# Causal attention with a routed feed-forward on one core: the last chunk's first two groups of heads worked with 512 queries at once

### What does this kernel compute?

```
x = x + attention(layernorm(x))          # causal, 16 heads of 8, rotary positions, then @ w_out
x = x + ffn(layernorm(x))                # base_W, base_b + shared low rank (R = 16)
                                         # + 6 routed experts (R = 16), the best 2 by softmax of the logits
scores = einsum('bhqd,bhkd->bhqk', q, k) * scale, masked to k <= q
attn   = softmax(scores);  out = einsum('bhqk,bhkd->bhqd', attn, v)
```

### What does the change do?

The last chunk (tiles 12 to 15) was two pieces of two tiles, each with all four groups. Now groups 0 and 1 are worked in a piece of all four tiles (29 units for each group: 26 full ones, two that hold the diagonal's ends, one in the middle, all of 1024 columns), and groups 2 and 3 in two pieces of two tiles as before (14 and 16 units for each group, one of each being a half unit of 512 columns). The chunk has 118 units instead of 120. Normalising goes group by group for tiles 12 to 15, into a third place of `att`. The jobs are dealt over the new stretches: the rest of the feed-forward of tiles 4 to 7 and all of that of tiles 8 to 11 in the piece of 58 units, C1 and C2 in the next 28, and the eleven jobs of tiles 12 and 13 in the last 32 (before: 64). The passes of the one exponential on VectorE have new places, and three jobs of the third chunk moved by one unit.

```diff
--- before.py
+++ after.py
@@ -89,7 +89,9 @@
 
 
 PREPS = ((0, 2), (2, 2), (4, 4), (8, 4), (12, 4))
-PIECES = ((0, 2), (2, 2), (4, 4), (8, 4), (12, 2), (14, 2))
+PIECES = ((0, 2), (2, 2), (4, 4), (8, 4), (12, 4), (12, 2), (14, 2))
+PIECE_GROUPS = (range(NG), range(NG), range(NG), range(NG), (0, 1), (2, 3), (2, 3))
+GROUPS = [(i, g) for i, groups in enumerate(PIECE_GROUPS) for g in groups]
 FINISHES = ((0, 4), (4, 4), (8, 4), (12, 2), (14, 2))
 NPREP, NPIECE, NFINISH = len(PREPS), len(PIECES), len(FINISHES)
 NEW_PREP = {next(i for i, (at, n) in enumerate(PIECES) if at + n > t0): p for p, (t0, _) in enumerate(PREPS)}
@@ -134,7 +136,7 @@
     units, blocks = [], []
     for i, (t0, tiles) in enumerate(PIECES):
         of_piece = []
-        for g in range(NG):
+        for g in PIECE_GROUPS[i]:
             end = (i, g) == (NPIECE - 1, NG - 1)
             work = group_work(t0, tiles, end, GROUPS_BY_DVE.get((i, g)))
             if end:
@@ -167,7 +169,7 @@
 BUFFER = {u: n % NPB for n, u in enumerate(UNITS_BY_ACT)}
 LAST_IN_BUFFER = {u: UNITS_BY_ACT[n - NPB] for n, u in enumerate(UNITS_BY_ACT) if n >= NPB}
 PASS_TABLE = {
-    (3, 3): (0, 0, 1, 3, 8, 9, 10, 10, 10),
+    (3, 3): (0, 0, 1, 1, 4, 9, 9, 10, 12),
 }
 AFTER_TABLE = {
     (3, 3): 16,
@@ -258,22 +260,25 @@
 ROWS_BY_POOL = 2
 
 
-FINISH_CUTS = (5, 7)
+FINISH_CUTS = (5,)
+ATT_AT = (0, 1, 0, 1, 2)
 ORDER = (
     [(name, 1) for name in FIRST_KEPT],
     [(name, 2) for name in SECOND],
     [(name, 3) for name in LATER],
     [(name, 4) for name in LATER] + [(name, 0) for name in FINISH] + [(name, 1) for name in FINISH[:FINISH_CUTS[0]]],
-    [(name, 1) for name in FINISH[FINISH_CUTS[0]:]] + [(name, 2) for name in FINISH[:FINISH_CUTS[1]]],
-    [("C1", 4), ("C2", 4)] + [(name, 2) for name in FINISH[FINISH_CUTS[1]:]] + [(name, 3) for name in FINISH],
+    [(name, 1) for name in FINISH[FINISH_CUTS[0]:]] + [(name, 2) for name in FINISH],
+    [("C1", 4), ("C2", 4)],
+    [(name, 3) for name in FINISH],
 )
 PLACES = (
     (0, 0, 2, 2, 2),
     (0, 1, 1, 3, 6, 6, 7, 11, 15, 15),
     (6, 9, 10, 11, 12, 18, 22, 23, 25, 30, 34, 37, 40),
-    (0, 0, 0, 8, 11, 17, 26, 34, 34, 34, 35, 37, 40, 45, 47, 53, 53, 53, 57, 59, 62, 65, 68, 72, 73, 78, 83, 83, 83),
-    (5, 9, 10, 17, 18, 25, 31, 35, 41, 42, 45, 46, 51),
-    (0, 5, 13, 13, 13, 21, 21, 28, 28, 35, 35, 37, 45, 46, 51, 53, 55),
+    (0, 0, 0, 8, 11, 17, 26, 34, 34, 34, 35, 37, 40, 45, 47, 52, 52, 54, 57, 59, 62, 65, 68, 72, 73, 78, 83, 83, 83),
+    (4, 8, 11, 14, 17, 21, 24, 25, 29, 31, 31, 34, 38, 41, 46, 50, 54),
+    (5, 9),
+    (5, 6, 8, 10, 12, 14, 16, 22, 22, 26, 29),
 )
 
 
@@ -379,7 +384,7 @@
         va = sb("va", [P, NT, H, DH + 1])
         pbuf = sb("pbuf", [P, NPB, 2 * CH])
         oq = sb("oq", [P, NG, TQ, SQ])
-        att = sb("att", [P, 2, TQ, NG, DH])
+        att = sb("att", [P, 3, TQ, NG, DH])
 
         xn = sb("xn", [P, 2, TC, D])
         xnT = sb("xnT", [P, 2, CH])
@@ -932,14 +937,15 @@
                     ins = normal_row(nc.vector, dst[:, t, :], 0, t, tile + t)
                 then(ins)
 
-            def normalise(f, groups, blocks):
-
-                heads = oq[:, groups, blocks, :]
+            def normalise(f, groups, blocks, first=0):
+
+                mine = slice(first + blocks.start, first + blocks.stop)
+                heads = oq[:, groups, mine, :]
                 shape = [P, groups.stop - groups.start, blocks.stop - blocks.start, DH]
-                then(nc.vector.reciprocal(rec[:, groups, blocks], heads[:, :, :, DH]))
-                then(nc.vector.tensor_tensor(att[:, f % 2, blocks, groups, :].rearrange("p b g d -> p g b d"),
+                then(nc.vector.reciprocal(rec[:, groups, mine], heads[:, :, :, DH]))
+                then(nc.vector.tensor_tensor(att[:, ATT_AT[f], blocks, groups, :].rearrange("p b g d -> p g b d"),
                                              heads[:, :, :, 0:DH],
-                                             rec[:, groups, blocks].unsqueeze(3).broadcast_to(shape), ALU.mult))
+                                             rec[:, groups, mine].unsqueeze(3).broadcast_to(shape), ALU.mult))
 
             def evacuate(block_index):
 
@@ -947,16 +953,22 @@
                 i, g = b["i"], b["g"]
                 f = FINISH_OF[i]
                 tile, nt = PIECES[i]
-                first = (tile - FINISHES[f][0]) * P // SQ
+                chunk_at = FINISHES[f][0] if f < NFINISH - 2 else FINISHES[NFINISH - 2][0]
+                first = (tile - chunk_at) * P // SQ
                 mine = slice(first, first + nt * P // SQ)
                 dve.wait_ge(block_done, ISSUED[block_index] + 1)
                 nc.vector.transpose(oq[:, g, mine, :].rearrange("p b r -> p (b r)"),
                                     po[:, output(i, g, 0, nt * P)]).then_inc(o_free, 1)
-                dve.wait_ge(o_free, i * NG + g + 1)
+                dve.wait_ge(o_free, GROUPS.index((i, g)) + 1)
                 if block_index == TIE_BLOCK:
                     then(nc.vector.tensor_scalar(tie_first[:, :, :], low[:, :, :], TIE, None, ALU.mult))
-                if f == NFINISH - 1:
-                    normalise(f, slice(g, g + 1), mine)
+                if tile >= FINISHES[NFINISH - 2][0]:
+                    for part in range(NFINISH - 2, NFINISH):
+                        t0, tiles = FINISHES[part]
+                        own = range(max(t0, tile), min(t0 + tiles, tile + nt))
+                        if own:
+                            at = (t0 - chunk_at) * P // SQ
+                            normalise(part, slice(g, g + 1), slice(0, tiles * P // SQ), at)
                 elif g == NG - 1 and tile + nt == sum(FINISHES[f]):
                     normalise(f, slice(0, NG), slice(0, FINISHES[f][1] * P // SQ))
 
@@ -1086,7 +1098,7 @@
                     set_flag(c, product)
                 elif name == "A":
                     then(nc.vector.transpose(feat[:, 0:nt * P],
-                                             att[:, c % 2, 0:nt * P // SQ, :, :].rearrange("p b g d -> p (b g d)")))
+                                             att[:, ATT_AT[c], 0:nt * P // SQ, :, :].rearrange("p b g d -> p (b g d)")))
                 elif name == "O":
                     then(nc.vector.tensor_tensor(xs[:, tiles, :], by_tile, xs[:, tiles, :], ALU.add))
                 elif name == "M1":
@@ -1159,7 +1171,7 @@
                 wide = nt * P
                 scale = rstd[:, 0, :]
                 nc.vector.transpose(feat[:, 0:wide],
-                                    att[:, f % 2, 0:wide // SQ, :, :].rearrange("p b g d -> p (b g d)")).then_inc(end_turned, 1)
+                                    att[:, ATT_AT[f], 0:wide // SQ, :, :].rearrange("p b g d -> p (b g d)")).then_inc(end_turned, 1)
                 dve.wait_ge(ffn_in, 16 * 6)
                 dve.wait_ge(end_raw, 1)
                 dve.wait_ge(end_scale, 1)
@@ -1376,12 +1388,12 @@
                 else:
                     pe.wait_ge(exp_ready, EXPS_THROUGH[last_unit])
                 if blk["first"]:
-                    group = i * NG + g
+                    group = GROUPS.index((i, g))
                     pe.wait_ge(v_ready, 2)
                     if group and not second_of_two(i, g):
                         pe.wait_ge(o_free, group)
                 elif blk["last"] and second_of_two(i, g):
-                    pe.wait_ge(o_free, i * NG + g)
+                    pe.wait_ge(o_free, GROUPS.index((i, g)))
                 terms = value_terms(blk)
                 for m, (kt, q0, n, sources) in enumerate(terms):
                     for j, (u, at) in enumerate(sources):
```

### What does the profiler show before the change?

The page is one execution under the profiler, slowest core; times in us unless marked ns, Lnnn a source line. Parts: engine busy times, 40 slices in busy tenths (PEclk is TensorE's granted clock), DMA queues, the critical chain, the costliest instruction groups (busy, mean ns, idle before and its releaser), DMA issues.

```text
span 290.2 us, 7549 instructions
## 1 busy us (share of the span) xinstructions
PE 275.2 (95%) x3009; PEld 105.9 (37%) x3011; DVE 148.8 (51%) x415; ACT 270.0 (93%) x313; POOL 68.3 (24%) x142
## 2 busy tenths in 40 slices
PE   7978989999999999999999999999999999999996
PEld 3744332222132222132234334454344445434454
DVE  6876957686142376534367976410621612515114
ACT  8778899899999999999998999999999999999952
POOL 3646465423404013030040040201103010103003
PEclk9999999999999999999999999999999999999999
DMA  6444443004520000000000540001000001000000
GB/s 197 123 108 105 127 112 112 2 1 110 151 68 2 5 0 2 0 2 0 2 0 2 162 130 3 2 3 38 0 3 3 2 2 36 2 2 2 21 0 18
DMA packets 15832, 12.08 MB, mean 42 GB/s; under 512 B 2145, under 2 KB 14802, under 8 KB 15794
## 3 DMA queue, kind: packets, MB, share of 16 engines
q1 hardware_dynamic: 15026, 10.90, 13.5%
q0 software_dynamic: 192, 0.39, 0.5%
q10 hardware_dynamic: 576, 0.26, 0.3%
HBM read 4.21 MB, written 1.05 MB: 18 GB/s over the span
## 4 chain that ended last, share of the span: by engine, by line
PE 50%; ACT 26%; issue 15%; DVE 7%; ACTq 0%; DVEq 0%
ACT pbuf L874 25%; PE po L1388 23%; PE ps L1360 14%; PE ps L1528 2%; PE pm L1404 1%; PE pm L1398 1%; PE pm L1458 1%; PE pm L1410 1%; PE pm L1466 1%; PE ps L1404 1%; DVE rest L973 1%; PE pm L1452 1%; DVE rot L980 1%; DVE xn L573 1%; PE pm L1462 1%
## 5 line engine op out<-in xcount | busy, mean ns | idle before, releaser
L874 ACT ACTIVATE pbuf<-ps 128x1024 f32<-128x1024 f32 (+1 forms) x279 | 252.6, 1077 | 6.7 <-PE ps L1360 5.7
L1388 PE MATMUL po<-pbuf,va 128*9 128x256 f32 (+3 forms) x1792 | 143.4, 425 | 0.8 <-DVE oq L953 0.5
L1360 PE MATMUL ps<-qst,kst 64*128 64x256 bf16 (+3 forms) x892 | 96.4, 297 | 6.2 <-ACT pbuf L874 2.7
L788 POOL TENSOR_SCALAR_AFFINE_SELECT pbuf<-pbuf 128x256 f32<-128x256 f32 (+1 forms) x104 | 49.5, 500 | 190.0 <-ACT pbuf L874 188.1
L1360 PEld LDWEIGHTS ps<-qst,kst 64*128 64x128 bf16 x892 | 30.7, 94 | 104.4 <-ACT pbuf L874 78.6
L1388 PEld LDWEIGHTS po<-pbuf,va 128*9 128x9 f32 x1792 | 35.3, 89 | 54.4 <-issue 31.7
L953 DVE STREAM_TRANSPOSE oq<-po 128x256 f32<-128x256 f32 (+1 forms) x24 | 12.9, 539 | 54.4 <-PE po L1388 54.1
L973 DVE TENSOR_TENSOR rest<-pm,sinT 32x512 f32<-32x512 f32 x16 | 11.0, 687 | 0.3
L1103 DVE TENSOR_TENSOR lg<-pm,rbias 128x24 f32<-128x24 f32 (+1 forms) x4 | 0.7, 180 | 15.1 <-PE pm L1458 15.1
L1404 PE MATMUL ps<-xnT,wqkv 128*128 128x256 f32 (+1 forms) x24 | 7.9, 458 | 0.0
L1121 DVE TENSOR_TENSOR xs<-pm,xs 128x512 f32<-128x512 f32 (+1 forms) x4 | 2.5, 624 | 10.5 <-PE pm L1466 10.5
(11 more groups left out here) (193 smaller groups left out, 209.2 us busy)
## 6 DMA issues: line engine op xcount, KB each, us to landing
qst<-parts SPq DMA_DIRECT2D x18, 128.0 KB, 2.5
kst<-parts SPq DMA_DIRECT2D x18, 128.0 KB, 2.7
xs<-x_dram SPq DMA_DIRECT2D x4, 256.0 KB, 3.5
cosT<-rope_c_dram SPq DMA_DIRECT2D x3, 256.0 KB, 3.9
sinT<-rope_s_dram SPq DMA_DIRECT2D x3, 256.0 KB, 4.2
out_dram<-xs SPq DMA_DIRECT2D x3, 256.0 KB, 2.3
kst<-parts SPq DMA_DIRECT2D x8, 64.0 KB, 2.2
qst<-parts SPq DMA_DIRECT2D x7, 64.0 KB, 2.4
```

The costliest lines, as they stand in the source:

```text
L788: ins = nc.gpsimd.affine_select(out=edge, in_=edge, compare_op=ALU.is_ge, fill=0.0, base=0, pattern=[[0, edge.shape[1]], [1, P]], channel_ ...
L874: nc.scalar.activation(probs[:, :, 0:width], ps[:, SLOT[u], :, 0:width], ACT.Exp, scale=SCALE).then_inc(exp_ready, 1)
L1360: ins = nc.tensor.matmul(ps[:, SLOT[u], e, place:place + n], side(kst, e)[:, g * 2 + pair, key:key + P], side(qst, e)[:, g * 2 + pair, q:q ...
L1388: ins = nc.tensor.matmul(po[32 * j:32 * j + DH + 1, output(i, g, q0, n)], va[:, kt, g * GH + j, :], probabilities(u)[:, at:at + n], start= ...
```

### How fast was the old version?

| | before |
|---|---|
| median of 3 runs | 292.51 us (292.24 to 292.63) |
| profiled execution, its own time | 292.11 us |
| its span in the profile | 290.2 us |
| PE busy | 275.2 us (95%) |
| ACT busy | 270.0 us (93%) |
| DVE busy | 148.8 us (51%) |
| POOL busy | 68.3 us (24%) |
| exponentials on ACT, line 874 | 279, 252.6 us, mean of one 1077 ns |
| matmuls by the values, line 1388 | 1792, 143.4 us |
| matmuls of the scores, line 1360 | 892, 96.4 us |

### What did the forecast say?

ScalarE was taken to bound the last chunk; fewer exponentials at the 512-query pace would save 0.4 to 1.5 us, taken as 0.9 us, with nothing added elsewhere: 291.6 us from 292.51 us, range 290.4 to 292.9 us.

### What happened to the run time?

Slower: a run takes 0.87% more time than it did.

The changed kernel takes 294.87 us (median of 3 runs, 294.65 to 295.3) against 292.51 us: a ratio of 1.0087, 95% interval 1.0067 to 1.0106, so slower by 2.4 us. Its profiled execution has a span of 292.9 us against 290.2 us; TensorE's granted clock is 0.999 of full speed, as before (0.998). The kernel before was timed again beside the experiments, with medians of 292.92 us (9 runs) and 292.94 us (19 runs); its spans there had a median of 290.5 and 290.6 us, against 293.1 us over the three runs of the changed kernel. So the loss is 2.4 us by the medians timed together and 2.5 to 2.6 us by the spans.

The account below looks back on a forecast made before the run.

Parts of the forecast that it names:

- ScalarE bounds the stretch: From 168 us on, ScalarE's 115 exponentials had 1.1 us of idle time before them; TensorE's weight loads waited 19.2 us for ScalarE.
- TensorE's savings come out of slack, only the exponentials count: Groups 0 and 1: half as many, twice as long matmuls save nothing; only the exponentials' number and pace count.
- Two exponentials fewer, 0.4 us or more saved: Groups 0 and 1: 58 full exponentials replace 56 full and 4 half; 54.2 us instead of 54.62 us, 0.4 us saved.
- 0.934 us for each 512-query exponential as in the third chunk, and better with thinner jobs: Groups 0 and 1: 0.934 us each as in the third chunk; at 0.915 us, 53.1 us together, 1.5 us saved.
- Groups 2 and 3 and the tail stay as they are, nothing is added there: Groups 2 and 3 keep their units, the tail behind the last exponential stays; nothing added.
- The denser jobs may put short waits before ScalarE and eat a part: Eleven jobs of tiles 12 and 13 in 32 units instead of 64 may make ScalarE wait, eating part of the gain.
- the way to the other side: 512-query groups at 0.94 us per exponential take the whole gain, denser jobs cost more: 293.4 us; slower had chance 0.15.
- another microsecond: Last 32 units: the denser jobs hold TensorE, and with it ScalarE, for this much more, in the 293.4 us case.
- the 0.9 us saved: Whole kernel: the saving taken, between 0.4 us at 0.934 us and 1.5 us at 0.915 us for each exponential.

### Why was the prediction wrong?

In this part a unit is one filling of a PSUM slot with scores and its exponential on ScalarE (1024 columns, or 512 in a half unit); the jobs are the other work, placed between units: O is the output projection, X a transpose, R the router's product, U another transpose, F the feed-forward's last products, C1 and C2 products of weights for the tail. A stall is what the step from the end of one exponential to the end of the next has over 917 ns (490 ns in a half unit).

The main cause of the slowdown, 294.87 us against 292.51 us, is the new dealing of the jobs, not the 512-query groups. The eleven jobs of tiles 12 and 13 were moved from the last 64 units of the chunk into the last 32; in the kernel before, with nothing else changed, this move alone took the time from 292.92 to 294.69 us. Both kernels without these and the other feed-forward jobs of the last chunk take the same time, 289.93 us with the 512-query groups and 289.80 us without. With the changed kernel's dealing kept and all groups put back in halves the time was 295.97 us, not below the changed kernel's 294.87 us. In terms of the trace the change cost 0.80 us of stalls in the chunk's first 86 units, 0.99 us of stalls in its last 32 and 0.85 us behind the last exponential, and gave 0.13 us back.

- "ScalarE bounds the stretch": right. Undisturbed, one full exponential ends 917 ns after the other in either form, and both forms reach this pace. But the 1.1 us of idle time that was read for the kernel before is too little: by the steps its last chunk had 2.63 us of stalls.
- "TensorE's savings come out of slack, only the exponentials count": half right, and the half that was missing decides. TensorE has slack, but little: in the undisturbed 512-query stretch a pair of units keeps it 1.83 us, the time of two exponentials, of which it waits 0.3 us; with nothing to wait for it does a pair in about 1.52 us. The matmuls of the two forms are equally long in sum, so twice as long matmuls gave no slack. TensorE in the changed kernel, undisturbed:

```profile
180.63 1.05 PE L1400 MATMUL po<-pbuf,va 128*9 128x512 f32 x8
181.60 0.92 PE L1372 MATMUL ps<-qst,kst 64*128 64x512 bf16 x4
```

  The 0.92 us of the scores has the wait for ScalarE in it; behind a job they take 0.60 us, as the following rows show, around F and then O in the 512-query stretch:

```profile
189.34 1.16 PE L1410 MATMUL pm<-wbase,feat 128*128 128x128 f32 x8
190.33 1.06 PE L1478 MATMUL pm<-wup,lowT 113*128 113x128 f32 x8
191.32 0.39 PE L1372 MATMUL ps<-qst,kst 64*128 64x512 bf16 x2
...
192.62 0.60 PE L1372 MATMUL ps<-qst,kst 64*128 64x512 bf16 x4
...
194.45 1.16 PE L1464 MATMUL pm<-wout,feat 128*128 128x128 f32 x8
```

  F's two parts (189.34 to 191.39 us) hold TensorE for 2.0 us. The scores lead ScalarE by three PSUM slots at most, so it ran dry (0.51 and 0.27 us in its timeline), and O came four units behind F, before TensorE had caught up: another 0.56 us of stalls. Before, the two stood ten units apart, and O's stall was 0.04 us. With the same distances and the groups in halves O again had 0.6 us, so this is the dealing too.
- "Two exponentials fewer, 0.4 us or more saved": the term was mis-sized. The four half exponentials that went cost 0.49 us each, two full ones that came 0.917 us each: 4 x 0.49 - 2 x 0.917 = 0.13 us. The Trainium skill states in "ScalarE: Activation LUTs", section "What ACT_TABLE_LOAD costs", that an ACTIVATE with immediate operands takes 186 ns and 0.833 ns for each element of a row, and that successive ones overlap by about 93 ns. By that, an estimate, a full one would step by 946 ns and a half one by 520 ns, and the change would give 0.19 us. The trace has the slope, (917 - 490) / 512 = 0.834 ns, and some 30 ns less of the fixed part; the measured steps decide.
- "0.934 us for each 512-query exponential as in the third chunk, and better with thinner jobs": wrong. The two 512-query groups took 56.27 us between evacuations, 0.970 us for each of 58, where 53.1 to 54.2 us was expected and 54.62 us was the time before. The third chunk's three groups of 58.86 us have 1.09 us of stalls in them, 0.017 us for each of 63, which is all that 0.934 us has over 0.917 us; and the jobs were not thinner in the new stretch, which has 3.39 us of stalls, 0.058 us for each unit. It holds seventeen jobs in 58 units, nine of them products of four tiles, against seven such products in the first 56 units before. The first 86 units of the chunk have 3.35 us of stalls (a few steps are a little under 917 ns, hence less than 3.39 us) against 2.55 us in the 88 before.
- "Groups 2 and 3 and the tail stay as they are, nothing is added there": this is the step that failed most. It put the cost of the denser jobs at nothing in the sum, and the runs showed 1.84 us in its place. Their units stayed, but their last 32 took 28.16 us instead of 26.39 us. 0.99 us of it are stalls of ScalarE, nearly all at the router product R, whose logits the exponential of the gates waits for. With X and R one unit earlier this stall fell from 0.97 to 0.48 us. Another part of it falls together with GpSimd's masks: VectorE's last operation on the logits took 0.54 us in the changed kernel, during a mask, and 0.17 us before, with none; no run separates the two. The other 0.85 us is the end (between evacuations the two come to 1.77 us). TensorE before, F's last part and the last blocks of value matmuls:

```profile
270.52 0.61 PE L1466 MATMUL pm<-wup,lowT 113*128 113x128 f32 x4
...
277.42 2.78 PE L1388 MATMUL po<-pbuf,va 128*9 128x256 f32 x48
```

  and in the changed kernel, F's two parts and the same last blocks:

```profile
277.42 0.71 PE L1410 MATMUL pm<-wbase,feat 128*128 128x128 f32 x4
277.97 0.61 PE L1478 MATMUL pm<-wup,lowT 113*128 113x128 f32 x4
...
280.14 2.78 PE L1400 MATMUL po<-pbuf,va 128*9 128x256 f32 x48
```

  F used to end 6 us ahead of the last value matmuls. Now it ends 1.6 us ahead of them, and they run until 282.92 us although the last exponential was done at 281.27 us. Without U and F of these tiles the evacuation came 0.93 us behind the last exponential again, not 1.79 us.
- "The denser jobs may put short waits before ScalarE and eat a part", and in the way to the other side, "another microsecond": named, but sized at 1 us where the last 32 units and the end cost 1.84 us and the first 86 another 0.80 us. And it was coupled to a slow 512-query form, which the runs without jobs do not show: the dealing by itself turned the sign. The forecast of 291.6 us was 3.3 us too low; by the trace, which gives 3.4 us, 1.84 us of that is the last 32 units and the end, 0.80 us the stalls of the first 86 units, and 0.77 us the part of the 0.9 us saved that was not there.

What stays open: how the 0.80 us of the first 86 units comes about. By the stalls' places, O of tiles 8 to 11 has 0.5 us more than before, F of tiles 8 to 11 0.3 us more, R of tiles 4 to 7 0.3 us more, and C1 has its 0.27 us no longer; none of these was moved alone. The new places of the passes on VectorE were not tried alone either; the third chunk, where they stand, takes as long as before. A variant that has the 512-query groups with a sparser dealing was not tried.

### What carries over to other kernels?

Where one engine paces and another feeds it from a few slots, price side work by the slack of the feeding engine in the units around it. Here that was 0.3 us in each two units of 1.83 us, so a product of 2.0 us needs some thirteen units to be paid back, an estimate from these numbers. The next product of 1.1 us cost 0.56 us of stalls four units behind it, and 0.04 us ten units behind it, presumably because the feeding engine's lead of three slots takes up a part. A product near the end leaves no units to pay it back: here it cost 0.85 us. A change of tiling that forces the side work into fewer units has to be costed by its stalls first; its own saving can be as small as 0.1 us. To get a pace, take the steps between the ends of successive instructions in an undisturbed stretch, not a stage's mean, which has the stage's stalls in it.

### What did the runs show of the hardware?

The exponential's step was 917 ns for 1024 columns and 490 ns for 512, constant within some 6 ns through two 512-query groups and the halves alike, while single instructions are listed with a mean of 1122 ns: the durations overlap, the steps don't. The same stall came back to the hundredth of a microsecond in other programs with the same jobs in the same units (0.96, 0.97, 0.97 and 0.97 us at R of tiles 12 and 13). Not every stall does: the one at R of tiles 4 to 7 was 0.73, 0.72 and 0.87 us in three programs that are alike up to it. So a stall read from one trace is good to some 0.15 us.

A VectorE operation on 12 columns, both of its inputs in SBUF, took 0.17 us with GpSimd idle and 0.54 to 0.59 us when it started during a mask of GpSimd, and ended with that mask, in five programs. The two operations before it, one with an input in PSUM and one with a single input, took 0.17 us each, beside the masks too.
